# Reordered softplus, low parts and transfers, and a normalisation in two operations, in a fused four-block kernel

## The edit

The second softplus moves from VectorE's set-up into the first tile's scan, behind the pair 2; the sign of A is put in by ScalarE and not by VectorE; the diagonals' first half is built ahead of the last four shifts, from an identity in another bank; TensorE's last three gate products and ScalarE's set-up are put in another order, and some early buffers change places. In attention each part's normalisation is one tensor-tensor operation on two blocks and not two tensor-scalar operations, so it also covers the columns that GpSimd set to zero. GpSimd makes the output chunk 5's low part ahead of pair 19's subtraction, ScalarE takes pair 19 in the group after, and pair 20's transfer is issued right behind pair 19's and not two weight chunks later.

```diff
@@ -384,8 +384,9 @@
     scratch = ssm_at("scratch", [P, 8192])
     early = Places(nc, "early", scratch_at, end)
     wx, wdt = early("wx", [P, KI, NX]), early("wdt", [P, D_IN])
-    ssm_raw, ssm_sq, ssm = early("raw", [NX, SEQ]), early("sq", [NX, SEQ]), early("ssm", [P, SEQ])
+    ssm, _ = early("ssm", [P, SEQ]), early("gap", [P, SEQ])
     log1p = early("log1p", [P, KI * SEQ])
+    ssm_raw, ssm_sq = early("raw", [NX, SEQ]), early("sq", [NX, SEQ])
     rstd_bc, rstd_wide = early("rstd_bc", [P, TT * RMS_PARTS]), early("rstd_wide", [P, TT * NX])
     conv_mid = [early(f"conv{i}", [P, SEQ]) for i in range(4)]
 
@@ -470,7 +471,7 @@
     by_half = lambda ap: ap.rearrange("p (t n) -> p t n", t=TT)
     LOG_PARTS = ((0, 2), (2, KI))
     ps_x, ps_m, ps_r, ps_b = ps[0:NX, 0, 0:SEQ], bank(5)[:, 0:TT * RMS_PARTS], ps[0:NX, 5, 0:SEQ], bank(6)[:, 0:TT * P]
-    DT_BANKS, SPREAD_BANK, LOG_BANK, IDENT_BANK = (7, 4, 0, 5), 2, 1, 7
+    DT_BANKS, SPREAD_BANK, LOG_BANK, IDENT_BANK = (7, 4, 0, 5), 2, 1, 6
     ps_dt = lambda f: bank(DT_BANKS[f % 4])[:, 0:SEQ]
     bias_dt = lambda f: vec[:, V_BDT + f:V_BDT + f + 1]
 
@@ -520,11 +521,11 @@
         mm.then_inc(b_spread, 1)
         for f in range(2, 4):
             dt_product(f)
+        pe.wait_ge(b_lo, 1)
+        nc.tensor.transpose(bank(IDENT_BANK)[:, 0:P], ident, ident).then_inc(ident_spread, 1)
         in_block(pe, KI + 3)
         for f in range(4, KI):
             dt_product(f)
-        pe.wait_ge(shifted, 5)
-        nc.tensor.transpose(bank(IDENT_BANK)[:, 0:P], ident, ident).then_inc(ident_spread, 1)
         in_block(pe, KI + 4)
 
     def steps_act(act):
@@ -537,6 +538,8 @@
             gate_act(act, f)
         nc.scalar.preload_act_table_set(EXP_TABLES)
         nc.scalar.activation(vec[:, V_AL:V_D], vec[:, V_AL:V_D], ACT.Exp).then_inc(a_exp, 1)
+        act.wait_ge(a_exp, 1)
+        nc.scalar.activation(vec[:, V_AL:V_D], vec[:, V_AL:V_D], ACT.Copy, scale=-1.0).then_inc(a_done, 1)
         gate_act(act, SILU_GATES)
         act.wait_ge(b_flipped, 1)
         nc.scalar.activation(by_half(bh[:, :]), flipped_b(), ACT.Copy).then_inc(b_hi, 1)
@@ -583,25 +586,20 @@
         dve.wait_ge(inverse_turned, 1)
         dve.wait_ge(x_kept, 1)
         nc.vector.tensor_tensor(ssm[0:NX, :], ssm_raw[:, :], ps_r, ALU.mult).then_inc(normed, 1)
-        for f in range(2):
-            shift(dve, f)
         dve.wait_ge(b_hi, 1)
         nc.vector.tensor_tensor(by_half(bl[:, :]), flipped_b(), by_half(f32(bh[:, :])), ALU.subtract).then_inc(b_lo, 1)
-        for f in range(2, 4):
+        for f in range(4):
             shift(dve, f)
-        dve.wait_ge(a_exp, 1)
-        nc.vector.tensor_scalar(vec[:, V_AL:V_D], vec[:, V_AL:V_D], -1.0, None, ALU.mult).then_inc(a_done, 1)
         soft_plus(dve, 0)
         dve.wait_ge(dt_done, 1)
         for d in [decay_first] + decay:
             nc.vector.memset(by_state(d)[:, :, 0:1], 0.0).then_inc(heads_zero, 1)
+        dve.wait_ge(gate_prod, 4)
+        dve.wait_ge(ident_spread, 1)
+        diagonals(nc.vector, diag_h, bh, 0, bank(IDENT_BANK)[:, 0:P]).then_inc(diag_made, 1)
         for f in range(4, KI):
             shift(dve, f)
-        dve.wait_ge(gate_prod, 4)
-        dve.wait_ge(ident_spread, 1)
-        for t in range(TT):
-            diagonals(nc.vector, diag_h, bh, t, bank(IDENT_BANK)[:, 0:P]).then_inc(diag_made, 1)
-        soft_plus(dve, 1)
+        diagonals(nc.vector, diag_h, bh, 1, bank(IDENT_BANK)[:, 0:P]).then_inc(diag_made, 1)
 
     def shift(dve, f):
         dve.wait_ge(pre, f + 1)
@@ -735,16 +733,17 @@
         act.wait_ge(dt_done, 1)
         act.wait_ge(heads_zero, 5)
         decay_start(0)
-        gate_act(act, SILU_GATES + 2)
+        gate_act(act, 4)
+        turn(0)
+        decay_pair(0, 0)
+        gate_act(act, 5)
+        decay_pair(0, 1)
         exp_part(act, 1)
-        turn(0)
+        decay_pair(0, 2)
+        log_part(act, 1)
+        gate_act(act, 6)
+        gate_act(act, 7)
         skip(0)
-        decay_pair(0, 0)
-        log_part(act, 1)
-        for f in range(SILU_GATES + 3, KI):
-            gate_act(act, f)
-        for p in range(1, 3):
-            decay_pair(0, p)
         for f in range(4 * PIECES + 2, 5 * PIECES):
             in_high(act, f)
         for s in range(TILES):
@@ -794,8 +793,10 @@
                 if p in slot_of:
                     h = slot_of[p] // 2
                     at_least(dve, summed_pool, (s - (2 if h == 0 else 1)) * SLOTS + h + 1)
-                    if s == 0 and h == 1:
+                    if s == 0 and p == 2:
                         dve.wait_ge(stored, 16)
+                    if s == 0 and p == 3:
+                        dve.wait_ge(dt_done, 2)
                     dst = half_slot(r, slot_of[p])
                 nc.vector.tensor_tensor_scan(dst, decay_of(r, p), state_of(r, p), 0.0, ALU.mult, ALU.add).then_inc(scanned, 1)
                 if i is not None:
@@ -803,6 +804,8 @@
                         dve.wait_ge(c_first, 16 * 2)
                     dve.wait_ge(scanned, scans_by(s, OWN_AT[i]))
                     nc.vector.tensor_tensor(own[i], state_of(r, OWN_AT[i]), weights(4 * SLOTS + NC * i, NC), ALU.mult).then_inc(weighted, 1)
+                if (s, p) == (0, 2):
+                    soft_plus(dve, 1)
                 if p == PAIRS - 3 and s < TILES - 1:
                     u_low_part(dve, s + 1)
                 if p == 0 and s > 1:
@@ -876,16 +879,16 @@
                 mm = add(own[i][:, n * SEQ:(n + 1) * SEQ])
             mm.then_inc(summed, 1)
 
-        pe.wait_ge(b_lo, 1)
         pe.wait_ge(shifted, KI)
         flip(0)
-        for f in range(KI + 5, 2 * KI):
-            in_block(pe, f)
+        in_block(pe, KI + 5)
         pe.wait_ge(gate_done, 6)
         pe.wait_ge(diag_made, TT)
         pe.wait_ge(diag_low, TT)
         for p in range(3):
             inflow(0, p)
+        in_block(pe, KI + 6)
+        in_block(pe, KI + 7)
         pe.wait_ge(gate_done, KI)
         for s in range(TILES):
             last = s == TILES - 1
@@ -1125,11 +1128,14 @@
     N_SUMS = F1 // 2
 
     DIFFS_MLP0, DIFFS_KV = 9, 4
+    DIFFS_AFTER_EXP = [(), (), (), (), (), (), (19,), ()]
     DIFFS_AHEAD = [(), (), (), (), (), (18,), (20,), ()]
-    DIFFS_OF_GROUP = [(13,), (14,), (15,), (16,), (17,), (19,), (), ()]
+    DIFFS_OF_GROUP = [(13,), (14,), (15,), (16,), (17,), (), (), ()]
+    DIFFS_BEFORE_LOW = [(13,), (14,), (15,), (16,), (17,), (18,), (20,), ()]
+    DIFFS_AFTER_LOW = [(), (), (), (), (), (19,), (), ()]
 
     DIFFS_AFTER = {11: (0, 1), 12: (2,), 13: (3,), 15: (4,), 16: (5,), 18: (6,), 19: (7,), 20: (8,), 21: (9, 10), 23: (11,),
-                   24: (12,), 25: (13,), 27: (14,), 28: (15,), 30: (16,), 32: (17,), 34: (18,), 36: (19,), 38: (20,)}
+                   24: (12,), 25: (13,), 27: (14,), 28: (15,), 30: (16,), 32: (17,), 34: (18,), 36: (19, 20)}
     diff_sums, row_sums, coeff = keep_late("diff_sums", [P, 3, N_SUMS]), keep_late("row_sums", [P, 3]), keep_late("coeff", [P, 3])
     d_in, d_sub, d_abs, d_sign = [sem("diff_in0"), sem("diff_in1")], sem("diff_sub"), sem("diff_abs"), sem("diff_sign")
     rows_summed, total, coeff_done = sem("rows_summed"), sem("diff_total"), sem("coeff_done")
@@ -1348,8 +1354,6 @@
                 nc.tensor.matmul(mask_at[j], ident16[:, :], mask16[:, :, :], start=False, stop=True).then_inc(scored, 1)
 
         def turn_probs(g):
-            if g == 0:
-                pe.wait_ge(ends_zero, 2)
             at_least(pe, p_kept, TT * g)
             for j, part in enumerate(PARTS):
                 pe.wait_ge(p_normed, 2 * g + j + 1)
@@ -1440,6 +1444,8 @@
                 ins.then_inc(exped_p, 1)
             if g + 1 < GROUPS:
                 keep_queries(g + 1)
+            for i in DIFFS_AFTER_EXP[g]:
+                diff_act(act, i)
             for name in HIGHS_AFTER_EXP[g]:
                 split_high(act, name)
             for n, t in enumerate((1, 0)):
@@ -1484,9 +1490,11 @@
                 dve.wait_ge(exped_p, 2 * g + j + 1)
                 nc.vector.reciprocal(inv[:, part[0]:part[1] + 1], sums[:, part[0]:part[1] + 1]).then_inc(inverse_p, 1)
                 dve.wait_ge(inverse_p, 2 * g + j + 1)
-                for b in part:
-                    ins = nc.vector.tensor_scalar(probs[:, b, 0:live(b)], probs[:, b, 0:live(b)], inv[:, b:b + 1], None, ALU.mult)
-                ins.then_inc(p_normed, 1)
+                if g == 0:
+                    dve.wait_ge(ends_zero, 2 - j)
+                both = probs[:, part[0]:part[1] + 1, 0:live(part[1])]
+                factors = inv[:, part[0]:part[1] + 1].rearrange("p (b a) -> p b a", a=1).broadcast_to((P, 2, live(part[1])))
+                nc.vector.tensor_tensor(both, both, factors, ALU.mult).then_inc(p_normed, 1)
             if g + 2 < GROUPS:
                 rotate(g + 2)
             if g + Q_AHEAD < GROUPS:
@@ -1502,12 +1510,14 @@
 
     def att_pool(pool):
         pool.wait_ge(v_prod, 2 * TT)
-        for b in (0, 2):
+        for b in (2, 0):
```

(4 more changed lines are left out.)

## The computation

```python
# block 1, a state-space layer: 1024 channels, 16 states each
dt = softplus(ts @ W_dt.T + b_dt)
A = -exp(A_log)
state = state * exp(dt_t[..., None] * A) + (dt_t * u_t)[..., None] * B_t[:, None, :]   # 256 steps
y = einsum('bdn,bn->bd', state, C_t)
y = (y + x * D) * silu(gate);  return y @ W_out.T
# block 2: a gated MLP with 1376 hidden channels
# block 3: attention, 32 heads in 8 groups
attn = softmax(where(causal, q @ k.T * scale, -1e9));  out = attn @ v;  return out @ Wo.T
# block 4: a gated MLP whose weights are made of a pair of matrices
d = w - base;  coeff = mean(abs(d));  W = base + coeff * sign(d)
```

## Where the time went without the edit

| what | value |
|---|---|
| time, median of 3 runs (lowest to highest) | 400.31 us (400.07 to 400.9) |
| the profiled execution's own time, and the span of its slowest core | 399.29 us, 397.3 us |
| spans of all cores | 390.5 to 397.3 us |
| busy: TensorE, VectorE, ScalarE, GpSimd | 90%, 75%, 63%, 58% |
| mean rate of the transfers over the span | 189 GB/s |
| rate in the fortieths of the span from 278 to 328 us | 289, 317, 308, 271, 322 GB/s, then 266 |
| the chain that ended last: TensorE, "issue", GpSimd, VectorE | 37%, 19%, 14%, 10% |
| the largest GpSimd line of the chain, the weighting L680 | 7% |
| a normalisation pair, 192 and 256 wide, at 278.76 us | 0.58 us |
| a VectorE tensor-tensor of 512 elements, L1499 | 0.69 us |
| `beside_pair<-in_mlp_pair`, median from issue to landing | 8.0 us |

### Profiler output for the unedited kernel

One profiled execution on the slowest core, in us unless ns is written; L12 is line 12 of the kernel. 1 busy time (PEld: TensorE's weight loads), 2 busy tenths in 40 slices (PEclk: granted clock), 3 DMA queues, 4 the chain that ended last, 5 costly groups with the idle time before them and its releaser, 6 DMA issues.

```text
span 397.3 us, 6147 instructions; the slowest of 8 cores (390.5 to 397.3 us)
## 1 busy us (share of the span) xinstructions
PE 357.2 (90%) x2283; PEld 314.8 (79%) x2283; DVE 299.8 (75%) x421; ACT 249.9 (63%) x473; POOL 230.0 (58%) x163
## 2 busy tenths in 40 slices
PE   7999798988899998999799999987999849999992
PEld 6968698888898887998589888766888648888840
DVE  4755899999999868668787886768689664758732
ACT  3785879977677346469643699896999755201100
POOL 1498579999998316444546436279599598000000
PEclk9899989999999999999999999998999969999998
DMA  7971950200100646999983896797889963218400
GB/s 203 327 248 45 287 202 0 107 1 2 55 0 2 211 113 206 282 325 326 308 266 164 270 318 258 247 310 289 317 308 271 322 266 119 94 48 287 143 0 26
DMA packets 14845, 75.22 MB, mean 189 GB/s; under 512 B 1616, under 2 KB 2016, under 8 KB 9184
## 3 DMA queue, kind: packets, MB, share of 16 engines
q1 hardware_dynamic: 14672, 74.77, 57.0%
q10 hardware_dynamic: 144, 0.07, 0.1%
HBM read 74.56 MB, written 0.28 MB: 188 GB/s over the span
## 4 chain that ended last, share of the span: by engine, by line
PE 37%; issue 19%; POOL 14%; DVE 10%; ACT 8%; DMA 8%; SPq 1%; POOLq 0%; DVEq 0%; ACTq 0%
PE psum L354 8%; PE psum L356 8%; PE psum L355 8%; POOL ssm_scratch L680 7%; DMA keep_raw<-in_w_in 4%; DMA beside_pair<-in_mlp_pair 4%; PE psum L361 3%; ACT keep_wh L261 3%; POOL beside_pair L1148 2%; PE psum L860 2%; PE psum L1347 2%; POOL ssm_scratch L668 2%; DVE work_probs L1488 2%; PE psum L1338 1%; PE psum L1359 1%
## 5 line engine op out<-in xcount | busy, mean ns | idle before, releaser
L1148 POOL TENSOR_TENSOR beside_pair<-beside_pair 128x512 f32<-128x512 f32 x42 | 69.0, 1667 | 52.2 <-DMA beside_pair<-in_mlp_pair 50.8
L680 POOL TENSOR_TENSOR ssm_scratch<-ssm_scratch,ssm_cm 128x1024 f32<-128x1024 f32 x23 | 54.7, 2387 | 9.3 <-DVE ssm_scratch L800 9.3
L261 ACT ACTIVATE keep_wh<-keep_raw 128x2048 fp32r<-128x2048 f32 (+3 forms) x31 | 57.8, 1871 | 1.5 <-PE psum L356 1.2
L271 DVE TENSOR_TENSOR keep_wl<-keep_raw,keep_wh 128x2048 fp32r<-128x2048 f32 (+3 forms) x21 | 50.6, 2415 | 7.7 <-ACT keep_wh L261 7.6
L307 POOL TENSOR_TENSOR keep_ln_small<-keep_ln_small,keep_minus_half 128x1 f32<-128x1 f32 x13 | 7.6, 586 | 81.4 <-DVE keep_ln_small L303 81.4
L271 POOL TENSOR_TENSOR keep_wl<-keep_raw,keep_wh 128x512 fp32r<-128x512 f32 x32 | 46.4, 1481 | 8.5 <-ACT keep_wh L261 8.4
L354 PE MATMUL psum<-keep_xh,keep_wh 128*128 128x256 f32 x168 | 48.6, 289 | 0.4 <-DVE keep_xl L337 0.3
L355 PE MATMUL psum<-keep_xl,keep_wh 128*128 128x256 f32 x168 | 47.7, 284 | 0.0
L356 PE MATMUL psum<-keep_xh,keep_wl 128*128 128x256 f32 x168 | 47.6, 283 | 0.0
L860 PE MATMUL psum<-keep_const,ssm_scratch 128*128 128x128 f32 x272 | 36.5, 274 | 5.9 <-POOL ssm_scratch L680 5.7
L354 PE MATMUL psum<-over_split_diag_h,over_normed_u_turned_h 128*128 128x256 f32 x112 | 35.4, 316 | 3.1 <-DVE over_normed_u_turned_l L818 2.4
(11 more groups left out here) (212 smaller groups left out, 963.9 us busy)
## 6 DMA issues: line engine op xcount, KB each, us to landing
beside_pair<-in_mlp_pair SPq DMA_DIRECT2D x21, 1024.0 KB, 8.0
keep_raw<-in_mlp_pair SPq DMA_DIRECT2D x10, 1024.0 KB, 5.7
keep_raw<-in_w_q SPq DMA_DIRECT2D x8, 1024.0 KB, 10.1
keep_raw<-in_w_o SPq DMA_DIRECT2D x8, 1024.0 KB, 10.3
keep_raw<-in_w_gu SPq DMA_DIRECT2D x5, 1024.0 KB, 9.3
keep_raw<-in_w_kv SPq DMA_DIRECT2D x5, 1024.0 KB, 8.6
keep_raw<-in_w_in SPq DMA_DIRECT2D x3, 1024.0 KB, 13.5
keep_raw<-in_w_out SPq DMA_DIRECT2D x2, 1024.0 KB, 16.4
```

What stands on the lines that cost most here:

```text
L261: nc.scalar.activation(hi_of(name), raw_of(name), ACT.Copy).then_inc(w_hi, 1)
L271: ins = eng.tensor_tensor(lo_of(name)[:, part], raw_of(name)[:, part], f32(hi_of(name)[:, part]), ALU.subtract)
L680: nc.gpsimd.tensor_tensor(slot[h][s % 2], slot[h][s % 2], weights(4 * h, 4), ALU.mult).then_inc(weighted_pool, 1)
L1148: ins = nc.gpsimd.tensor_tensor(dw[i % 2][:, part], dw[i % 2][:, part], dm[i % 2][:, part], ALU.subtract)
```

## Measured

Run time went down by 1.4%.

The changed kernel took 394.33 us (median of 5 runs, 392.04 to 395.48) against 400.07 us for the kernel before (median of 5, 399.01 to 400.9): 5.7 us less, ratio 0.9857 with a 95% interval of 0.983 to 0.9883. On another chip the same pair took 390.7 and 397.8 us, ratio 0.9805 (0.9752 to 0.9858). In a few executions the cores of one die are several per cent slower whatever the kernel; every time and ratio here is of the other executions. The forecast of 392.0 us was 2.3 us too low and its range of 388.0 to 396.5 us held the time.

The account below looks back on a forecast made before the run. It took little but the changed work to hold the end of three stages: scan start, first attention groups, seventh group. Gains 2.0 + 3.0 + 5.0 = 10.0 us, less 1.7 us for transfers, gave 8.3 us: 392.0 us, range 388.0 to 396.5.

Parts of the forecast that it names:

- first term: Scan set-up: first scan near 44.7 instead of 48.72 us, 2.0 us of the 4 us counted where GpSimd's weighting takes over.
- The three savings named for the first scan: VectorE before the first scan: 1.80 us negation removed, 1.76 us softplus moved after four scans, 1.46 us logarithm wait removed.
- Second term: First attention groups: wide normalisation replaces narrow operations of 2.73 us; 3.0 us of TensorE's 3.2 us wait return.
- In the next four groups TensorE is the limit: The four attention groups after the first ones: TensorE sets the pace and nothing returns.
- Third term: Seventh attention group: TensorE's 6.4 us stall for the sixth output chunk's low part goes entirely; 5.0 us stay.
- The last pair should land about 3 us sooner: Late attention: pair 20, no longer behind two weight chunks, lands about 3 us sooner; its processing then sets the next product.
- The 1.7 us taken back for full transfer engines: Middle groups: transfers near their limit, so an earlier front meets later weights; 1.7 us deducted from 10.0 us.

## Looking back

### Why the time fell by 5.7 us and not by 8.3 us

**The main cause.** Almost half of the gain comes from the order of GpSimd's work and of the transfers in the last two attention groups: the stretch from the sixth attention output to the end of attention fell from 32.0 to 29.5 us on the mean of the cores. It needs both halves of the reordering. With neither it takes 32.0 us, with the last pair's transfer early but the sixth output chunk's low part (chunk 5 in the code) made late 31.9 us, with the low part early but the transfer late 32.6 us, with both 29.4 to 29.5 us. The other shares of the 5.2 us by which attention ends sooner are 1.7 us from the first block and 1.3 us from the first six outputs, less 0.3 us between them. The slowest core sets the device's time, and between the two profiled executions it gained 7.3 us where the mean core gained 5.2 us.

**The prediction's first term: 2.0 us from the scan's set-up. Right.** The first scan was forecast for 44.7 us and started at 43.8 us on the mean, 4.4 us sooner; block 1 ended 1.7 us sooner, and with the set-up alone undone it ended 1.6 to 1.8 us later. Two details were off. The three savings named for the first scan, 1.80, 1.76 and 1.46 us, add up to 5.0 us and the forecast counted 4.0 without saying why. And it charged the softplus inside the scan with 1.76 us; it took 2.61 us there, with 0.46 us more for a decay.

**Second term: 3.0 us from the normalisation in the first groups. Half measured.** The mechanism is right: in the kernel before, TensorE waited 3.2 us in three waits on the slowest core for narrow operations stretched from 0.58 to over 2.5 us beside GpSimd, and afterwards not at all on the slowest core and 0.4 us on three others. The size isn't: from the first to the sixth output the mean of the cores fell by 1.3 us. The 3.2 us were read from the slowest core; on the mean of the eight cores that wait was 1.25 us (250 to 272 us). The slowest core's first group took 13.19 us at a granted clock of 0.87, another's 13.05 us at the same clock, and the six others took 10 to 11 us at 1.00. With the normalisation alone undone the six outputs took 2.7 us longer than in the changed kernel: 1.4 us of it in the first group, as in the kernel before, and 1.0 us in the sixth, where the new order of GpSimd's work put the old narrow operations beside a subtraction and a low part without a pause. The forecast of 0.65 and 0.4 us for the wide operations held only where GpSimd was idle (0.69 and 0.42 us); in the middle groups they took up to 1.75 and 1.3 us.

**"In the next four groups TensorE is the limit" was wrong.** GpSimd is: after the change it was busy for 40.00 of 40.00 us on all eight cores, while TensorE had 38.0 to 39.5 us, and its subtraction of 3.2 us and low part of 7.1 us fill the period of 10.2 us. The period is the same before and after, as the wide normalisation and GpSimd now hold each other up (a pair's subtraction takes 3.0 to 3.2 us instead of 2.5 to 2.6 us) where before GpSimd held up VectorE alone. With the normalisation undone GpSimd had 2 to 5 us of 40 to spare again. The conclusion drawn from it, that nothing returns in those groups, held for the change as a whole.

**Third term: 5.0 us of the 6.4 us stall in the seventh group stay. This is the step that failed by its size: 2.5 us stayed.** The stall went, as forecast, and with it the low clock of that stretch (0.78 to 1.00 on one core): the seventh output came 5.2 us sooner on the mean relative to the sixth. But the eighth came 2.7 us later relative to the seventh: TensorE reached the seventh chunk sooner, and GpSimd could make its low part only after waiting for, and subtracting, the last pair. TensorE stood 1.3 to 3.1 us for it, on all eight cores, and on six of them the granted clock of that stretch fell from 1.00 to 0.85. The prediction named this sequence and priced it at 1.4 us; it cost 2.7 us.

**"The last pair should land about 3 us sooner" was right, and the gain of the last groups hangs on it.** With its transfer put back behind two weight chunks, and nothing else touched, the pair landed 9.8 us after the sixth output instead of 6.9 us on the mean of the cores, TensorE's wait for the next chunk's low part grew from 2.5 to 5.2 us, and the kernel took 394.6 instead of 390.7 us on the same chip. While the sixth chunk's low part was late, the last pair had time to land without TensorE waiting for it; once it was early, the last pair's landing plus 2.5 us of subtraction plus 5 us of low part became the next bound.

**The 1.7 us taken back for full transfer engines** didn't show as such: from the end of block 1 to the first output 0.3 us were lost, which is within what profiles differ by, and in the middle groups GpSimd was busy throughout and waited for no landing. Keeping the two weight chunks back until the last pair had landed shortened the last stretch by 0.6 us only. So the sum came out near by errors that partly cancel, and that is luck: terms too large by 0.3, 1.7 and 2.5 us, a deduction too large by 1.4 us. They leave 5.2 us.

**What stays open.** In the kernel before, the two cores with the lower clock took 13.1 us for the first group and the six others 10.5 us on the mean, against 9.8 us afterwards; how much of the two cores' loss is waiting and how much is clock was not separated. The ratio of the changed kernel was 0.9857 on one chip and 0.9805 on another; the intervals overlap, and whether the chip matters was not separated. A kernel with the seventh chunk's low part ahead of the last pair was not run.

### What to carry to other kernels

When a stall is taken away on an engine that works through a fixed list, find the next item that the consumer will reach sooner and follow its inputs back: if it hangs on a transfer, the transfer has to move too, or the stall only changes its place. Test both halves of such a pair of edits alone; here neither shortened the last stretch (31.9 and 32.6 us against 32.0) and the two together took 2.5 us off it. Size a wait on all cores, not on the slowest, and ask of two engines that slow each other which of them paces the loop, since a faster form on one may only hand the waiting over.

### What the runs showed of the hardware

- A tensor-tensor operation on two SBUF operands, 128x512, took 0.69 us where GpSimd was idle and up to 1.75 us beside its low part and subtraction; the subtraction went from about 2.5 to 3.2 us for two operations. Two tensor-scalar operations of 192 and 256 elements took 0.58 us where GpSimd was idle and 2.73 us beside its subtraction, which took 2.57 us there.
- The softplus of 128x1536 in one VectorE operation took 1.76 us in the set-up and 2.61 us in the scan, where GpSimd's product of 1.27 us began 0.3 us before it.
- In the changed kernel's stretch from the seventh to the eighth output, of 10.0 to 11.6 us, TensorE waited 1.3 to 3.1 us for the seventh chunk's low part. The granted clock over the stretch was 0.85 on six cores of eight. It stayed at 1.00 on one core that had waited 2.3 us and on one that had waited 1.3 us. In the kernel before, stalls of 4.9 to 6.8 us went with 0.72 to 0.81 over 15.7 to 18.3 us.
- The last pair's 1 MB took 9.1 us from issue to landing behind two weight chunks of the same queue, 6.2 us with the two issued right behind it, and 5.6 us with the two held back (means of eight cores).
